# Spreading the last two experts' weights through DRAM instead of by TensorE, with the running sum on VectorE and a new order of the attention slots

## The chip, the cores and the metric

The kernel runs on all 8 cores of one Trainium2 chip, one batch element on each, with the same program and no exchange between cores. The metric is the device time of one launch in microseconds (us), that of the slowest core. In the text, PE is TensorE (PEld its weight loads), DVE is VectorE, ACT is ScalarE, POOL is GpSimd and SP is SyncE, which here only issues transfers.

## What is computed

Each core takes one batch element x of 256 tokens by 128 channels. A modulation vector (SiLU of a condition times a 128 x 768 matrix) gives scales, shifts and two gates. Two attention layers follow, one causal and one full, both with 16 heads of 8 channels, and then a mixture of 8 experts (128 to 512 to 128) with the two best of 8 per token. All is float32.

```python
h = _layernorm(x, axis=-1) * (1 + ca) + sa
x = x + ga * _L0_attn_ref(h, ...)            # causal attention, 16 heads of 8
h = _layernorm(x, axis=-1) * (1 + cb) + sb
x = x + gb * _L0_ffn_ref(h, ...)

# in _L0_ffn_ref, after its own full attention x = x + o @ w_o + b_o:
h = _layernorm(x, ln2_g, ln2_b)
topv, topi = jax.lax.top_k(h @ gate_w + gate_b, 2)
gw = jax.nn.softmax(topv, axis=-1)
ew = jnp.sum(jax.nn.one_hot(topi, E) * gw[..., None], axis=1)     # tokens x 8
hid = jax.nn.relu(jnp.einsum('td,edf->etf', h, W1) + b1[:, None, :])
out_e = jnp.einsum('etf,efd->etd', hid, W2) + b2[:, None, :]
moe = jnp.einsum('etd,te->td', out_e, ew)
return x + moe
```

Every expert is computed for every token; `ew` is zero for the six experts that a token did not choose.

## The kernel before

The program is written by hand, engine by engine, in one block. Each engine works through its own instructions in the order in which they stand, and waits on semaphores for the others.

**The attention layers** (L = 0 and 1) are a list of slots per engine. For each kind of step a table says in which slot it stands: `PE_ROWS` (row scores of a head: queries on partitions, for the row maximum), `PE_PLACE` (the split q and k of a group of four heads are placed for the 32-row strips of the array), `PE_SHIFT` (the maxima are subtracted from the queries), `PE_COLS` (column scores, keys on partitions), `PE_VALUES` (probabilities times values for four heads), `PE_TURN` (transposes of the result), `PE_V_PROJ` (the projection V), `PE_MOD` (the modulation matmul), and the same for ACT (`ACT_EXPS` the exponentials, `ACT_STACK`, `ACT_SPLIT`, `ACT_SHIFT`, `ACT_Y_OUT` copies out of PSUM) and DVE (`DVE_MAX` the row maxima, `DVE_STACK`, `DVE_NORM`, `DVE_GATES`). The function `attention(L)` of each engine walks through its slots. Row scores of head n wait for the maximum of head n - 2, column scores of head n for the exponential of head n - 2. Scores of heads on different strips of the array can run side by side.

**Fillers.** `keep_clock(n)` (L858 to L863) issues matmuls on the bf16 tile `warm`, which is zero, over n units of 128 columns, up to 4 units in one matmul; nobody reads their result. `CLOCK` holds the number of units at nine places: start, behind the first biases, ahead of and behind the projections of layer 0, between the layers, the same two for layer 1, behind layer 1, and ahead of the first expert. `PE_HOLD` holds units ahead of a slot, for each layer, and `TAIL` two more ahead of the last transposes of a layer and ahead of the output projection.

**The experts.** PE computes `up(e)` (W1, 4 blocks by 3 products of split float32, 12 matmuls, L1110) and then `down(e - 1)` (W2, again 12, L1155), for e from 1 to 7. ACT applies the ReLU (L569) and rounds the high part of one half (L576); DVE makes the other parts in `lows` (L797, L801), which are stored in `q_stack` and `k_stack`. The result of an expert lies in PSUM with tokens along the free dimension, so its weights per token, `ew` (tokens on partitions), have to lie as a row copied over all 128 partitions. For this PE turns `ew` (`turn_weights`, L1164), ACT copies it out (`ewT`), and `spread_weights(m)` (L1183) multiplies it by a constant pattern `expert_rows` for experts 2m and 2m + 1, behind `up(e)` for e = 3 to 6. ACT copies the bank into `ew_bc` (L590). DVE weighs the expert's result (`weigh`, L807, into `weighted`, which lies in `probs`). POOL adds up the weighted results of experts 0 to 5 in `moe` (`accumulate`, L347), DVE adds expert 6 (L849) and weighs expert 7 in two halves. Then PE multiplies `moe` and the weighted expert 7 by the diagonal of the gate (L1208), and DVE adds the base and stores.

**Queues.** SP issues all loads and the first half of the output, ACT the load `cols` and the second half of the output.

Of the kernel before, what the change touches and what calls it, by code (L numbers as in the profile page):

```python
# [5 lines left out]
F32 = mybir.dt.float32  # L6
# [8 lines left out]
P = 128  # L15
# [22 lines left out]
PE_ROWS = ({0: 0, 1: 1, 3: 2, 5: 3, 6: 4, 8: 5, 10: 6, 11: 7, 15: 8, 18: 9, 19: 10, 22: 11, 25: 12, 28: 13, 31: 14, 34: 15},  # L38
           {0: 0, 1: 1, 3: 2, 5: 3, 7: 4, 8: 5, 10: 6, 13: 7, 15: 8, 17: 9, 19: 10, 21: 11, 26: 12, 27: 13, 32: 14, 34: 15})
# [17 lines left out]
ACT_STACK = ({2: 1, 4: 2, 12: 3},  # L57
             {3: 1, 5: 2, 7: 3})
ACT_SPLIT = ({3: 0, 8: 1, 16: 2, 23: 3},
             {4: 0, 10: 1, 14: 2, 23: 3})  # L60
ACT_V_OUT = ({5: 0},
             {2: 0})
ACT_SHIFT = ({6: 0, 11: 1, 20: 2, 27: 3},
             {6: 0, 13: 1, 18: 2, 27: 3})
ACT_EXPS = ({7: 0, 9: 1, 10: 2, 13: 3, 14: 4, 15: 5, 18: 6, 19: 7, 22: 8, 24: 9, 26: 10, 28: 11, 29: 12, 30: 13, 31: 14, 32: 15},
            {8: 0, 9: 1, 11: 2, 12: 3, 16: 4, 17: 5, 19: 6, 20: 7, 21: 8, 22: 9, 25: 10, 26: 11, 28: 12, 29: 13, 30: 14, 31: 15})
ACT_MOD = ({17: 0},
           {})
ACT_Y_OUT = ({21: 0, 25: 1, 33: 3},
# [24 lines left out]
def build(nc, io, out):  # L94
# [9 lines left out]
    with ctx:  # L104
# [28 lines left out]
        expert_rows = sb("expert_rows", [2 * E, E, P], F32R)  # L133
# [68 lines left out]
        ew_bc = sb("ew_bc", [P, E, T])  # L202

# [61 lines left out]
        ew_bc_full, ew_bc_done = sem("ew_bc_full"), sem("ew_bc_done")  # L265
# [27 lines left out]
        CONSTS, EARLY_CONSTS = 6, 4  # L293

# [3 lines left out]
        def _(sp):  # L298
# [20 lines left out]
        def _(pool):  # L319
# [21 lines left out]

            def accumulate(e):

                pool.wait_ge(weighted_done, e + 1)
                if e > 1:
                    pool.wait_ge(acc_done, e - 1)
                pool.tensor_tensor(moe[:, :], weighted[:, 0, :] if e == 1 else moe[:, :], weighted[:, e, :], ALU.add).then_inc(acc_done, 1)  # L347

# [46 lines left out]
            pool.tensor_tensor(expert_rows[:, :, :], ident[0:2 * E, 0:E][:, :, None].to_broadcast([2 * E, E, P]),  # L395
# [10 lines left out]
            for e in range(1, E - 2):  # L406
                accumulate(e)
# [449 lines left out]
        def _(pe):  # L857
# [317 lines left out]
            def spread_weights(m):  # L1175
# [4 lines left out]
                if m:  # L1180
                    pe.wait_ge(ew_bc_done, m)
# [95 lines left out]
```

## Time and profile before

| | us |
|---|---|
| median of 3 runs | 109.53 (109.06 to 110.02) |
| the profiled execution | 109.62 |
| its span on the slowest core (core 2) | 106.9 |
| spans of the 8 cores | 106.0 to 106.9 |
| PE busy | 100.0 (94% of the span) |
| DVE busy | 63.0 (59%) |
| ACT busy | 58.7 (55%) |
| POOL busy | 53.4 (50%) |

The span runs from the first to the last instruction of a core; the time of the execution is longer by what lies around it. PE's busy time counts its fillers too, and a matmul's end is modelled, so 94% doesn't mean that PE does useful work for 94% of the time. What counts is the chain that ended last: from the last instruction back, at each step to what released it.

### The profile page before, as it was taken

How to read it: one execution, taken by the hardware profiler on the slowest of the kernel's cores; microseconds unless marked ns; L12 is line 12 of the kernel's file. 1: busy time of each engine (PE TensorE's matmuls, PEld its weight loads, DVE VectorE, ACT ScalarE, POOL GpSimd, SP SyncE). 2: the span in 40 equal slices, each digit the busy share in tenths (PEclk: the TensorE clock that was granted, in tenths of full speed). 3: DMA queues.
4: the chain of work that ended last, by engine and by line, in shares of the span. 5: the costliest groups of instructions: out<-in, count | busy, mean ns of one | idle time of the engine just before them, and what ended most of it. 6: DMA issues, size and time to landing. Idle time of an engine off the chain costs nothing.

```text
span 106.9 us, 2055 instructions; the slowest of 8 cores (106.0 to 106.9 us)
## 1 busy us (share of the span) xinstructions
PE 100.0 (94%) x718; PEld 73.7 (69%) x718; DVE 63.0 (59%) x183; ACT 58.7 (55%) x143; POOL 53.4 (50%) x63
## 2 busy tenths in 40 slices
PE   5899999999999989999999999896999999999991
PEld 1677667757576564566876765373879988899990
DVE  5824756555632458289884463125399866677461
ACT  5736024647675314553394886515696879777700
POOL 6380399942232620799999999980500002421200
PEclk9999999999999999999999999999999999999999
DMA  2899983350000000003270000000000000000001
GB/s 59 177 214 269 314 284 100 126 196 3 0 0 3 6 0 0 3 0 98 98 202 0 0 0 0 6 0 0 0 0 0 9 0 0 0 3 0 0 0 49
DMA packets 3338, 5.93 MB, mean 56 GB/s; under 512 B 624, under 2 KB 2176, under 8 KB 3328
## 3 DMA queue, kind: packets, MB, share of 16 engines
q1 hardware_dynamic: 3040, 5.72, 18.4%
q10 hardware_dynamic: 288, 0.09, 0.3%
q8 instruction: 5, 0.08, 0.3%
q14 instruction: 5, 0.04, 0.1%
HBM read 5.68 MB, written 0.13 MB: 54 GB/s over the span
## 4 chain that ended last, share of the span: by engine, by line
PE 87%; DVE 5%; DMA 2%; ACT 2%; issue 2%; DVEq 0%
PE bank L1155 11%; PE bank L862 10%; PE bank L1110 9%; PE bank L1013 7%; PE bank L951 4%; PE bank L919 4%; PE bank L970 4%; PE bank L989 3%; PE bank L874 3%; PE bank L902 3%; PE bank L986 2%; PE bank L950 2%; PE bank L954 2%; DMA cols<-in_cols 2%; PE bank L1025 2%; PE bank L965 2%
## 5 line engine op out<-in xcount | busy, mean ns | idle before, releaser
L495 ACT ACTIVATE probs<-bank 128x384 f32<-128x384 f32 (+1 forms) x32 | 16.4, 542 | 6.6 <-PE bank L987 5.1
L340 POOL TENSOR_TENSOR W_low<-W,W_high 128x1024 fp32r<-128x1024 f32 x8 | 18.9, 2359 | 0.6
L337 POOL TENSOR_TENSOR W_high<-W,one 128x1024 fp32r<-128x1024 f32 x8 | 15.1, 1891 | 5.0 <-DMA W<-in_experts 5.0
L862 PE MATMUL bank<-warm 128*128 128x512 bf16 (+3 forms) x62 | 16.3, 375 | 1.2 <-DVE warm L598 1.1
L569 ACT ACTIVATE probs<-bank,cols 128x256 f32<-128x256 f32 x32 | 13.3, 466 | 4.8 <-PE bank L1110 4.8
L801 DVE TENSOR_TENSOR k_stack<-probs,q_stack 128x512 fp32r<-128x512 f32 x16 | 11.2, 708 | 5.6 <-ACT q_stack L576 5.4
L697 DVE TENSOR_REDUCE peak<-bank 128x2 f32<-128x512 f32 x16 | 10.5, 688 | 4.0 <-PE bank L955 3.3
L862 PEld LDWEIGHTS bank<-warm 128*128 128x128 bf16 x62 | 5.8, 103 | 6.3 <-DVE warm L598 1.1
L1155 PE MATMUL bank<-q_stack,W_high 128*128 128x256 f32 x32 | 9.7, 304 | 0.1
L1110 PE MATMUL bank<-h_high,W_high 128*128 128x256 f32 x32 | 9.4, 295 | 0.0
L1155 PE MATMUL bank<-q_stack,W_low 128*128 128x256 f32 x32 | 9.0, 282 | 0.0
L1110 PE MATMUL bank<-h_high,W_low 128*128 128x256 f32 x32 | 9.0, 282 | 0.0
L1155 PE MATMUL bank<-k_stack,W_high 128*128 128x256 f32 x32 | 9.0, 281 | 0.0
L1110 PE MATMUL bank<-h_low,W_high 128*128 128x256 f32 x32 | 8.9, 283 | 0.0
L694 DVE TENSOR_REDUCE peak<-bank 128x1 f32<-128x128 f32 x16 | 4.6, 290 | 6.3 <-PE bank L952 6.2
L1013 PE MATMUL bank<-probs,v_pad 128*32 128x256 f32 (+1 forms) x128 | 8.2, 358 | 0.0
L372 POOL TENSOR_SCALAR_AFFINE_SELECT probs<-probs 128x256 f32<-128x256 f32 x12 | 4.6, 408 | 7.1 <-ACT probs L495 7.1
L1155 PEld LDWEIGHTS bank<-q_stack,W_high 128*128 128x128 f32 x32 | 6.0, 189 | 1.2 <-DVE k_stack L801 0.6
L695 DVE TENSOR_REDUCE peak<-bank 128x1 f32<-128x256 f32 x16 | 6.6, 414 | 0.0
L347 POOL TENSOR_TENSOR moe<-moe,probs 128x256 f32<-128x256 f32 x4 | 2.9, 736 | 7.2 <-DVE probs L807 7.0
L347 POOL TENSOR_TENSOR moe<-probs 128x256 f32<-128x256 f32 x1 | 0.7, 727 | 11.6 <-DVE probs L807 11.6
L1110 PEld LDWEIGHTS bank<-h_high,W_high 128*128 128x128 f32 x32 | 6.1, 191 | 0.4 <-ACT h_high L559 0.2
(197 smaller groups left out, 246.6 us busy)
## 6 DMA issues: line engine op xcount, KB each, us to landing
W<-in_experts SPq DMA_DIRECT2D x8, 512.0 KB, 4.9
ew_bc<-in_w_first SPq DMA_DIRECT2D x2, 128.0 KB, 4.1
wmod<-in_L_wmod SPq DMA_DIRECT2D x1, 256.0 KB, 4.2
w_in<-in_w_in SPq DMA_DIRECT2D x1, 192.0 KB, 3.7
w_in<-in_L_ffn_w_qkv SPq DMA_DIRECT2D x1, 192.0 KB, 4.8
rows_bc<-in_rows SPq DMA_DIRECT2D x1, 132.0 KB, 4.0
x_in<-in_x SPq DMA_DIRECT2D x1, 128.0 KB, 2.5
wmod<-in_L_wmod SPq DMA_DIRECT2D x1, 128.0 KB, 3.0
```

Of the source, the lines that this page charges most:

```text
L337: pool.tensor_tensor(W_parts[0][:, e, :], W[:, e % W_RING, :], one[:, 0:1].to_broadcast([P, WIDE]), ALU.mult).then_inc(w_high, 1)
L340: pool.tensor_tensor(W_parts[1][:, e, :], W[:, e % W_RING, :], W_parts[0][:, e, :], ALU.subtract).then_inc(w_low, 1)
L372: ins = pool.affine_select(out=p, in_=p, compare_op=ALU.is_ge, fill=0.0, base=0, pattern=[[0, NT], [1, P]], channel_multiplier=-1)
L495: act.activation(p[:, 0:width], col_bank[n % 2][:, 0:width], ACT.Exp, scale=SCALE).then_inc(cols_free, 1)
L569: act.activation(hb[:, j, :], up_bank[j][:, 0:T], ACT.Relu, bias=cols[:, NV + e * NJ + j:NV + e * NJ + j + 1]).then_inc(hid_done, 1)
L695: dve.tensor_reduce(to[:, 1, :], src[:, P:3 * P], AX.X, ALU.max).then_inc(rows_free, 1)
L697: dve.tensor_reduce(to[:, :, 0], src[:, :].rearrange("p (t k) -> p t k", t=NT), AX.X, ALU.max).then_inc(rows_free, 2)
L801: dve.tensor_tensor(hp[1][:, js, :], hb[:, js, :], hp[0][:, js, :], ALU.subtract).then_inc(low_done, 1)
L862: pe.matmul(ps[:, 0:P * m], warm[:, :], warm[:, None, :].to_broadcast([P, m, P]), start=True, stop=True)
L1013: ins = pe.matmul(values_bank(g)[32 * c:32 * (c + 1), of_queries:T], v_pad[L][:, t, n, :], p[:, at:at + T - of_queries], start=(t == 0), s ...
L1110: return pe.matmul(up_bank[j][:, 0:T], W_parts[wp][:, e, P * j:P * (j + 1)], h3_parts[hp][:, :], start=(p == 0), stop=(p == 2))
L1155: ins = pe.matmul(down_bank[e % DOWN][:, 0:T], W_parts[wp][:, e, DFF + C * j:DFF + C * (j + 1)], hid_p[e % 2][hp][:, j, :], start=(j == 0 ...
```

## The change

1. Experts 6 and 7 no longer get their weights by PE and ACT. SP waits for the step that completes `ew`, stores the two columns of all tokens to a DRAM tensor `ew_rows`, waits for that, and reads them back broadcast over 128 partitions into `ew_far`, which is the place of experts 6 and 7 in `ew_bc`, with the two experts' weights alternating. The fourth `spread_weights` and its copy on ACT go; `expert_rows` has 6 experts.
2. The running sum `moe` moves from POOL (`accumulate`) to DVE, each addition right behind the weighing of its expert.
3. `CLOCK`, `PE_HOLD`, `TAIL` and the slot tables have other numbers.

```diff
-CLOCK = (13, 3, 9, 1, 56, 7, 12, 14, 16)
-PE_HOLD = ({0: 5, 2: 6, 6: 7, 40: 1, 42: 2, 48: 7},
-           {3: 5, 6: 2, 16: 10, 30: 6, 45: 8})
-TAIL = ((5, 0), (16, 0))
+CLOCK = (9, 1, 7, 3, 50, 1, 12, 10, 16)
+PE_HOLD = ({5: 2, 20: 5, 40: 1, 47: 4},
+           {3: 4, 16: 9, 30: 1, 33: 1, 45: 4, 47: 3})
+TAIL = ((8, 4), (11, 2))
...
-PE_V_PROJ = ({2: 0},
-             {2: 0})
-PE_PLACE = ({4: 1, 7: 2, 14: 3},
-            {4: 1, 6: 2, 11: 3})
+PE_PLACE = ({2: 1, 7: 2, 14: 3},
+            {4: 1, 6: 2, 11: 3})
+PE_V_PROJ = ({4: 0},
              {2: 0})
...
-PE_MOD = ({21: 0},
+PE_MOD = ({24: 0},
...
+        ew_far = ew_bc[:, E - 2:E, :].rearrange("p e t -> p (e t)").rearrange("p (t e) -> p t e", e=2)
+        ew_rows = nc.dram_tensor("ew_rows", (1, T, 2), F32, kind="Internal").ap()
...
+        EW_STEPS = 10
...
+            sp.wait_ge(ew_step, EW_STEPS)
+            sp.dma_start(ew_rows[0].rearrange("(t p) e -> p t e", p=P), ew[:, :, E - 2:E]).then_inc(ew_stored, 16)
+            sp.wait_ge(ew_stored, 16)
+            sp.dma_start(ew_far.rearrange("p t e -> p (t e)"),
+                         ew_rows.rearrange("n t e -> n (t e)").to_broadcast([P, T * 2])).then_inc(ew_far_in, 16)
             sp.wait_ge(result_done, 1)
...
-            for e in range(1, E - 2):
-                accumulate(e)
...
-                if 3 <= e < 3 + E // 2:
+                if 3 <= e < 2 + E // 2:
...
             def weigh(e):
                 dve.wait_ge(down_full, e + 1)
-                dve.wait_ge(ew_bc_done, e // 2 + 1)
+                if e < E - 2:
+                    dve.wait_ge(ew_bc_done, e // 2 + 1)
+                    of_e = ew_bc[:, e, :]
+                else:
+                    dve.wait_ge(ew_far_in, 16)
+                    of_e = ew_far[:, :, e - E + 2]
                 for q in (slice(0, P), slice(P, T)) if e == E - 1 else (slice(0, T),):
-                    dve.tensor_tensor(weighted[:, e, q], down_bank[e % DOWN][:, q], ew_bc[:, e, q], ALU.mult).then_inc(weighted_done, 1)
+                    dve.tensor_tensor(weighted[:, e, q], down_bank[e % DOWN][:, q], of_e[:, q], ALU.mult).then_inc(weighted_done, 1)
+                if 1 <= e < E - 1:
+                    dve.wait_ge(weighted_done, e + 1)
+                    if e > 1:
+                        dve.wait_ge(acc_done, e - 1)
+                    dve.tensor_tensor(moe[:, :], weighted[:, 0, :] if e == 1 else moe[:, :], weighted[:, e, :], ALU.add).then_inc(acc_done, 1)
...
-            dve.wait_ge(acc_done, E - 3)
-            dve.wait_ge(weighted_done, E - 1)
-            dve.tensor_tensor(moe[:, :], moe[:, :], weighted[:, E - 2, :], ALU.add).then_inc(acc_done, 1)
             weigh(E - 1)
```

On PE, near the start of layer 0, behind the first row scores (L950 to L952 row scores, L862 fillers, L926 the projection V, L919 the placing of group 1), the order before is:

```order
L862 MATMUL bank<-warm 128x512
L862 MATMUL bank<-warm 128x256
L926 MATMUL bank<-w_in,hT 128x128 x2
L950 MATMUL bank<-mask_qk,ident_bf 128x2x128
L951 MATMUL bank<-k_stack,q_stack 128x128
L952 MATMUL bank<-k_stack,q_stack 128x256
L919 MATMUL bank<-part_q_high,place_q_high 128x256
L919 MATMUL bank<-part_q_low,place_q_low 128x256
L919 MATMUL bank<-part_k_high,place_k_high 128x256
L919 MATMUL bank<-part_k_low,place_k_low 128x256
```

In the changed kernel, whose lines are 4 further down there (L923 the placing, L954 to L956 row scores, L930 V, L866 fillers), the same place reads:

```order
L923 MATMUL bank<-part_q_high,place_q_high 128x256
L923 MATMUL bank<-part_q_low,place_q_low 128x256
L923 MATMUL bank<-part_k_high,place_k_high 128x256
L923 MATMUL bank<-part_k_low,place_k_low 128x256
L954 MATMUL bank<-mask_qk,ident_bf 128x2x128
L955 MATMUL bank<-k_stack,q_stack 128x128
L956 MATMUL bank<-k_stack,q_stack 128x256
L930 MATMUL bank<-w_in,hT 128x128 x2
L866 MATMUL bank<-warm 128x256
```

The placing has moved to the front, V behind the row scores, and of 6 filler units 2 are left, in another place.

On PE, in the middle of layer 0, the modulation matmul (L1033) stands before the change behind column scores 3 (L986, L987) and ahead of row scores 11 and column scores 4 and 5:

```order
L986 MATMUL bank<-q_shift,k_stack 128x256
L987 MATMUL bank<-q_shift,k_stack 128x128
L1033 MATMUL bank<-wmod,silu_bc 128x512
L950 MATMUL bank<-mask_qk,ident_bf 128x2x128
L951 MATMUL bank<-k_stack,q_stack 128x128
L952 MATMUL bank<-k_stack,q_stack 128x256
L986 MATMUL bank<-q_shift,k_stack 128x256
L987 MATMUL bank<-q_shift,k_stack 128x128
L986 MATMUL bank<-q_shift,k_stack 128x256
L987 MATMUL bank<-q_shift,k_stack 128x128
```

In the changed kernel it (L1037) stands behind column scores 5 (L990, L991) and ahead of row scores 12 (L954 to L956) and column scores 6:

```order
L990 MATMUL bank<-q_shift,k_stack 128x256
L991 MATMUL bank<-q_shift,k_stack 128x128
L1037 MATMUL bank<-wmod,silu_bc 128x512
L954 MATMUL bank<-mask_qk,ident_bf 128x2x128
L955 MATMUL bank<-k_stack,q_stack 128x128
L956 MATMUL bank<-k_stack,q_stack 128x256
L990 MATMUL bank<-q_shift,k_stack 128x256
L991 MATMUL bank<-q_shift,k_stack 128x128
```

So it has moved back past row scores 11 and column scores 4 and 5.

On DVE, in the loop over the experts, at expert 4 (L801 and L797 are `lows`, L807 a weighing), the order before is:

```order
L801 TENSOR_TENSOR k_stack<-probs,q_stack 128x512
L797 CAST q_stack<-probs 128x512
L801 TENSOR_TENSOR k_stack<-probs,q_stack 128x512
L807 TENSOR_TENSOR probs<-bank,ew_bc 128x256 x2
L801 TENSOR_TENSOR k_stack<-probs,q_stack 128x512
```

In the changed kernel (L798 and L794 `lows`, L809 weighing, L814 the running sum) it reads:

```order
L798 TENSOR_TENSOR k_stack<-probs,q_stack 128x512
L794 CAST q_stack<-probs 128x512
L798 TENSOR_TENSOR k_stack<-probs,q_stack 128x512
L809 TENSOR_TENSOR probs<-bank,ew_bc 128x256
L814 TENSOR_TENSOR moe<-moe,probs 128x256
L809 TENSOR_TENSOR probs<-bank,ew_bc 128x256
L814 TENSOR_TENSOR moe<-moe,probs 128x256
L798 TENSOR_TENSOR k_stack<-probs,q_stack 128x512
```

Behind each weighing there is now an addition, ahead of the next expert's `lows`.

## Rows read from the trace of the kernel before

**Rows 1.** The page: its head, PE's granted clock by slices, the chain's shares

```profile
span 106.9 us, 2055 instructions; the slowest of 8 cores (106.0 to 106.9 us)
...
PEclk9999999999999999999999999999999999999999
...
PE 87%; DVE 5%; DMA 2%; ACT 2%; issue 2%; DVEq 0%
```

**Rows 2.** The chain in order of time (start us, us, what), experts 5 to 7

```profile
96.29 0.43 PE bank L1183 x2
96.72 1.62 PE bank L1155 x12
98.34 1.44 PE bank L1110 x12
99.78 1.44 PE bank L1155 x12
```

**Rows 3.** The chain at the start and between the layers

```profile
3.68 2.08 PE bank L874 x4
...
7.35 0.96 PE bank L862 x3
8.31 1.22 PE bank L902 x4
...
40.49 3.02 PE bank L862 x14
```

**Rows 4.** The chain in layer 0

```profile
11.99 0.43 PE bank L862 x2
...
14.64 0.55 PE bank L862 x2
...
24.68 0.37 PE bank L986
...
26.45 0.06 PE bank L986
```

**Rows 5.** The timeline in layer 0 (start, us, engine, line, operation), ACT and PE's weight loads

```profile
14.11 0.47 ACT L466 ACTIVATE k_stack<-bank,cols 128x256 fp32r<-128x256 f32 x1 [3.20 <-PE bank L919]
...
24.66 0.18 PEld L986 LDWEIGHTS bank<-q_shift,k_stack 32*128 32x128 f32 x1 [0.18 <-ACT probs L495]
```

**Rows 6.** The chain in layer 1, two fillers

```profile
50.01 0.28 PE bank L862
...
70.00 0.86 PE bank L862 x4
```

**Rows 7.** The timeline between the layers and in layer 1, DVE and ACT

```profile
42.96 0.35 DVE L617 TENSOR_SCALAR xn<-f,mean_var,rstd 128x128 f32<-128x128 f32 x1 [0.28 <-ACT rstd L423]
...
66.83 1.09 ACT L495 ACTIVATE probs<-bank 128x512 f32<-128x512 f32 x2 [0.37 <-PE bank L990]
...
70.28 0.22 DVE L714 TENSOR_TENSOR y_norm<-bank,y_inv 128x64 f32<-128x64 f32 x1
```

**Rows 8.** The timeline of the experts, DVE and POOL

```profile
83.03 0.18 DVE L830 TENSOR_TENSOR ew<-picked 128x16 f32<-128x16 f32 x1
...
93.36 0.97 DVE L801 TENSOR_TENSOR k_stack<-probs,q_stack 128x512 fp32r<-128x512 f32 x1 [0.94 <-ACT q_stack L576]
...
96.85 0.69 DVE L801 TENSOR_TENSOR k_stack<-probs,q_stack 128x512 fp32r<-128x512 f32 x1 [1.11 <-ACT q_stack L576]
...
100.34 0.69 DVE L801 TENSOR_TENSOR k_stack<-probs,q_stack 128x512 fp32r<-128x512 f32 x1 [1.27 <-ACT q_stack L576]
...
102.65 0.42 DVE L849 TENSOR_TENSOR moe<-moe,probs 128x256 f32<-128x256 f32 x1
103.51 0.49 DVE L807 TENSOR_TENSOR probs<-bank,ew_bc 128x128 f32<-128x128 f32 x2 [0.43 <-PE bank L1155]
...
92.17 1.61 POOL L347 TENSOR_TENSOR moe<-moe,probs 128x256 f32<-128x256 f32 x2 [2.42 <-DVE probs L807]
```

**Rows 9.** DMA issues: size, us from issue to landing

```profile
rows_bc<-in_rows SPq DMA_DIRECT2D x1, 132.0 KB, 4.0
```

More of the change, by code:

```diff
@@ L56 @@
             {0: 0, 1: 1})
[L57 to L61, printed above, removed]
-             {2: 0})
-ACT_SHIFT = ({6: 0, 11: 1, 20: 2, 27: 3},
+ACT_STACK = ({2: 1, 4: 2, 9: 3},
+             {2: 1, 5: 2, 7: 3})
+ACT_SPLIT = ({3: 0, 7: 1, 16: 2, 23: 3},
+             {3: 0, 10: 1, 14: 2, 23: 3})
+ACT_SHIFT = ({5: 0, 12: 1, 20: 2, 26: 3},
              {6: 0, 13: 1, 18: 2, 27: 3})
-ACT_EXPS = ({7: 0, 9: 1, 10: 2, 13: 3, 14: 4, 15: 5, 18: 6, 19: 7, 22: 8, 24: 9, 26: 10, 28: 11, 29: 12, 30: 13, 31: 14, 32: 15},
+ACT_EXPS = ({6: 0, 8: 1, 11: 2, 13: 3, 14: 4, 15: 5, 18: 6, 19: 7, 22: 8, 24: 9, 25: 10, 28: 11, 29: 12, 30: 13, 31: 14, 32: 15},
             {8: 0, 9: 1, 11: 2, 12: 3, 16: 4, 17: 5, 19: 6, 20: 7, 21: 8, 22: 9, 25: 10, 26: 11, 28: 12, 29: 13, 30: 14, 31: 15})
+ACT_V_OUT = ({10: 0},
+             {4: 0})
 ACT_MOD = ({17: 0},
            {})
-ACT_Y_OUT = ({21: 0, 25: 1, 33: 3},
+ACT_Y_OUT = ({21: 0, 27: 1, 33: 3},
              {15: 0, 24: 1, 32: 3})
@@ L73 @@
            {0: 0, 1: 1})
-DVE_MAX = ({2: 0, 3: 1, 4: 2, 6: 3, 8: 4, 9: 5, 10: 6, 11: 7, 12: 8, 13: 9, 15: 10, 16: 11, 17: 12, 18: 13, 19: 14, 20: 15},
+DVE_MAX = ({2: 0, 4: 1, 5: 2, 6: 3, 7: 4, 8: 5, 10: 6, 11: 7, 12: 8, 13: 9, 15: 10, 16: 11, 17: 12, 18: 13, 19: 14, 20: 15},
            {2: 0, 3: 1, 4: 2, 6: 3, 8: 4, 9: 5, 10: 6, 11: 7, 12: 8, 14: 9, 15: 10, 16: 11, 17: 12, 18: 13, 19: 14, 20: 15})
-DVE_STACK = ({5: 1, 7: 2, 14: 3},
+DVE_STACK = ({3: 1, 9: 2, 14: 3},
              {5: 1, 7: 2, 13: 3})
-DVE_NORM = ({21: 0, 24: 1, 28: 2, 29: 3},
+DVE_GATES = ({21: 0, 23: 1, 24: 2, 26: 3, 27: 4},
+             {})
+DVE_NORM = ({22: 0, 25: 1, 29: 2, 30: 3},
             {21: 0, 22: 1, 24: 2, 25: 3})
-DVE_GATES = ({22: 0, 23: 1, 26: 2, 27: 3, 30: 4},
-             {})
-DVE_LAST_Y = ({25: 0},
+DVE_LAST_Y = ({28: 0},
               {23: 0})
@@ L132, in build @@
         table = sb("table", [P, NT])
-        expert_rows = sb("expert_rows", [2 * E, E, P], F32R)
+        expert_rows = sb("expert_rows", [2 * E, E - 2, P], F32R)
         place = {name: sb(f"place_{name}", [P, HEADS, 32], F32R) for name in COPIES_OF}
@@ L340, in split_expert @@
                 pool.tensor_tensor(W_parts[1][:, e, :], W[:, e % W_RING, :], W_parts[0][:, e, :], ALU.subtract).then_inc(w_low, 1)
[L342 to L347, printed above, removed]
             def clear_values(L):
@@ L394, in _ @@
                 split_expert(e)
-            pool.tensor_tensor(expert_rows[:, :, :], ident[0:2 * E, 0:E][:, :, None].to_broadcast([2 * E, E, P]),
-                               ident[0:2 * E, E:2 * E][:, :, None].to_broadcast([2 * E, E, P]), ALU.add).then_inc(consts, 1)
+            pool.tensor_tensor(expert_rows[:, :, :], ident[0:2 * E, 0:E - 2][:, :, None].to_broadcast([2 * E, E - 2, P]),
+                               ident[0:2 * E, E:2 * E - 2][:, :, None].to_broadcast([2 * E, E - 2, P]), ALU.add).then_inc(consts, 1)
             pool.iota(iota_e[:, :], pattern=[[1, E]], base=0, channel_multiplier=0,
@@ L585, in _ @@
                     act.activation(ewT[:, :], turn_bank[0:2 * E, 0:T], ACT.Copy).then_inc(ewT_done, 1)
-                if 3 <= e < 3 + E // 2:
+                if 3 <= e < 2 + E // 2:
                     m = e - 3
                     act.wait_ge(ew_bc_full, m + 1)
-                    act.activation(ew_bc[:, 2 * m:2 * m + 2, :], turn_bank[:, :].rearrange("p (e t) -> p e t", e=2),
-                                   ACT.Copy).then_inc(ew_bc_done, 1)
+                    act.activation(ew_bc[:, 2 * m:2 * m + 2, :], turn_bank[:, :].rearrange("p (e t) -> p e t", e=2), ACT.Copy).then_inc(ew_bc_done, 1)
             act.wait_ge(result_done, 2)
@@ L1169, in second_biases @@
                 pe.wait_ge(b2_gated, 1)
-                pe.wait_ge(ew_bc_done, E // 2)
+                pe.wait_ge(ew_bc_done, E // 2 - 1)
                 pe.wait_ge(hid_done, (E - 1) * NJ + 1)
@@ L1179, in spread_weights @@
                     pe.wait_ge(consts, CONSTS)
-                if m:
+                else:
                     pe.wait_ge(ew_bc_done, m)
@@ L1188, in _ @@
                 up(e)
-                if 3 <= e < 3 + E // 2:
+                if 3 <= e < 2 + E // 2:
                     spread_weights(e - 3)
```

12 lines of the change are left out of this document (6 added, 6 removed).

## The prediction

> **What bounds the kernel now.** I read the page first: the slowest core's span is 106.9 us, and the chain that ended last is 87% PE [rows 1]. The profiled execution took 109.62 us, so 2.7 us lie around its span. The median of the three runs shown is 109.53, 0.09 below the profiled one. Then the chain in order of time, stage by stage, always with one question: is PE's next piece of work released by PE itself, or by another engine? In the experts (from 75 us) PE runs without a break, one expert after the other [rows 2]. In the first attention layer PE is also last nearly everywhere, and fillers (L862, matmuls on a tile of zeros whose result nobody reads) stand in the chain like work [rows 4]. In the second layer DVE and ACT come last at several points. Last, the timeline of DVE, ACT and POOL, to see what follows when PE comes earlier.
>
> A filler unit is 128 columns. In the chain, 14 fillers of 4 units take 3.02 us at 40 us, so a unit is 0.054 us; at 7.35 us 9 units take 0.96 us, 0.107 each [rows 3]. TensorE runs at 2.4 GHz there and at 1.2 GHz here, though the page grants its clock nine tenths or more in every slice [rows 1].
>
> **The change, part by part.**
>
> *Experts, PE.* Of four spreads (two matmuls, 0.43 us) the last goes. The down product behind it takes 1.62 us, one without a spread ahead of it 1.44 [rows 2]. The removal is worth 0.43 + (1.62 - 1.44) = 0.61 us; 0.43 if only the matmuls count. I take 0.61, the difference that the rows show. ACT loses one copy, which no one on the path waited for.
>
> *Experts, the broadcast.* The weights of all experts are ready behind the step at 83.03, so at 83.2 us [rows 8]. SP, which has nothing else to do by then, stores 2 KB of them to DRAM, waits, and reads 256 KB back over the partitions. No row shows this pair; nearest is the broadcast of 132 KB to all partitions, 4.0 us to landing among other loads [rows 9]. Twice that for the read and once for the store is 12 us, an estimate: in place at 95.2. The weighing of expert 6 needs it, behind the down product that ends at 99.78 + 1.44 = 101.22 [rows 2], or 100.6 after the change. Cost 0, with 5 us to spare; past that, each us late costs one. Behind the wait on SP's queue stands only the first half of the output, at the very end.
>
> *Experts, DVE.* It takes over POOL's five additions. The one it has now is 0.42 us. From the start of the first `lows` of expert 7 (100.34) to the end of that addition (103.07) it is 2.73 us, and just this is an expert's cost on DVE after the change [rows 8]. PE needs 2 x 1.44 = 2.88 us for an expert without a spread, 3.49 with one, so DVE fits. Tightest is expert 7: the `lows` of 6 start at 96.85, DVE is free at 99.58, those of 7 are due at 100.34 - 0.61 = 99.73. Margin 0.15 us. With expert 4 come two weighings and two additions, 0.9 us more, and end about when the next `lows` start (93.36); what these make is wanted by the down product at 96.72. Cost 0, bounds 0 and 0.2 us (0.1 more for an addition's wait, twice).
> One row runs the other way: the `lows` at 93.36 take 0.97 us and the others 0.69, while POOL adds from 92.17 to 93.78 [rows 8]. With POOL's additions this should go. The Trainium skill, "SBUF — State Buffer", section "Who interferes with whom", has it as a rule: only the port pair shared by VectorE and GpSimd contends, as an exclusive lock. By that rule DVE gets back the 0.28 us of this one row, and the sum stays as it is; the trace agrees (0.97 against 0.69).
>
> *Experts, the weighing of 7.* It lies on the path, in two halves, 0.49 us together [rows 8], and now reads its weights with a step of two elements. No row shows such a read. Bounds 0 and, at half rate, 0.5 us; I take 0, as neither the number of elements nor their type changes.
>
> *First layer, PE.* Ahead of V, 6 units cost 0.43 us of the chain; ahead of row scores 4, 7 units cost 0.55, though the k_stack they wait for was there at 14.58, before they began [rows 4, 5]. Now the placing of group 1 moves ahead of row scores 2, in the place of the first filler, and of the second 2 units stay (0.15 with their start): 0.98 - 0.15 = 0.83. New are 5 units at slot 20: -0.27. 2 units at slot 42 go: +0.11. Column scores 6 wait for ACT (weight load at 24.66) and cost 0.37 us of chain; those of 7, run beside row scores on other rows of the array, cost 0.06 [rows 4, 5]. The modulation matmul moves from ahead of row scores 11 to between column scores 5 and row scores 12, so ACT catches up meanwhile: +0.3. 4 new units ahead of the last values: -0.1, the rest hides behind ACT's last exponential. Sum 0.87; I take 0.75, as DVE's first stack copy now delays its row maxima by 0.4 us and some of that may return as a wait. Bounds 0 (each filler taken out becomes a wait) and 1.05.
>
> *Between the layers.* 56 units become 50. They end at 40.49 + 3.02 = 43.51 [rows 3], the normalised x is there at 42.96 + 0.35 = 43.31 [rows 7]. With the time for the wait that is 0.05 us, bounds 0 and 0.2.
>
> *Second layer.* 2 units go ahead of placing group 2: 0.07 of their 0.1 [rows 6]. At 67 us, 8 units become 4, but the last values end by exponential 15, ready at 66.83 + 1.09 = 67.92 [rows 7]: 0. The tail's 16 units become 11: they end at 70.86, y_norm at 70.50 [rows 6, 7], so 0.16 of the 0.27. The holds of 10 and 6 (now 9 and 1) stand ahead of waits for ACT and DVE: 0. Sum 0.23, bounds 0 and 0.4.
>
> *Start.* The 13 units ahead of the DMA of cols hide in its wait. Behind it 3 become 1 and 9 become 7, at 0.107 us: up to 0.43. But the clock rises while the first projections run (L902 x4, 1.22 us); if it rises when it did, work moved ahead of that runs at half rate and half is left: 0.2. Bounds -0.2 and 0.43.
>
> *Sum.* 0.61 + 0.75 + 0.05 + 0.23 + 0.2 = 1.84. From 109.62: 107.78; set against the median of 109.53: 107.7.
>
> **The rivals.**
>
> *Fillers become waits.* PE is early, but DVE's row maxima and ACT's exponentials set the pace. For it: in the second layer this is so at 67 us [rows 7]. Against: in the first the chain steps from PE to PE. Then the spread and 0.1 remain: 109.53 - 0.7 = 108.8. Chance 0.19.
>
> *The clock (slower).* PE has less to do at the start, between the layers and behind them; its clock rises later, or falls once. The price is in the start: from 3.68 us into the first projections at 8.31 PE is slow, some 5 us, and half of that is lost, 2.5 us [rows 3]. One such stretch takes back all of the gain (109.53 - 1.84 + 2.5 = 110.2), two make 112.7; level is 3.7 us of slow work, over 1% slower begins at 5.9. Against it: the gaps grow by 6 units, 0.3 us, at most. Chance 0.08. The Trainium skill, "TensorE: Matmul & The Clock Gate", section "What's actually happening", speaks for this rival: "the default state is throttled, and activity releases the throttle". The start agrees (0.107, later 0.054 us a unit).
>
> *DVE binds the experts.* With 0.25 us more for each addition, the `lows` of 7 come 0.1 late and the last addition 0.3; a strided read at half rate adds 0.5: 107.7 + 0.9 = 108.6. Against: the addition at 102.65 has its 0.42. A broadcast that comes after 100.6 belongs here too. Chance 0.09.
>
> **How the numbers follow.** Forecast 0.64, fillers as waits 0.19, DVE 0.09, clock 0.08. The bounds of the terms added up go from a loss of 0.5 us to a gain of 2.7; they won't all fall on one side, so the forecast's own range is 107.0 to 108.5. To hold 8 in 10 it reaches past the rival with the waits: 107.0 to 109.0. About 1% (1.1 us) can be told from no change. Below 108.4: nearly all of the forecast and part of the DVE case, 0.7. Above 110.6: most of the clock case, 0.06. The rest 0.24.
>
> **What would show it.** Right: three spreads in the chain, and 2.88 us from the `up` of expert 6 to that of 7; the first `lows` of each expert still released by ACT; the stretch from the first row scores to the first layer's statistics shorter by 0.7 us; the broadcast landed by 95 us. Wrong: idle time of PE ahead of row or column scores where fillers stood; 128 columns at 0.107 us after the first projections; DVE's weighing of 6 waiting for a DMA; the last weighing above 0.6 us.

## The result and the profile after

The changed kernel takes 108.07 us (median of 4 runs, 107.84 to 108.29) against 109.48 us for the kernel before (median of 4, 109.06 to 110.02). The ratio is 0.985, its 95% interval 0.981 to 0.988: faster by 1.4 us, where 1.84 was forecast. Here and below, medians and ranges are of all executions, while ratios leave out, on both sides, slow ones (over 1.5% above the fastest of the same kernel, or one half of the chip over 1% longer at a lower clock). The profiled execution took 108.29 us, with 106.2 us of span on the slowest core (core 5) against 106.9 [rows 1].

The program is the same on all cores, so each span can be cut into stages by the start times of the same instructions (that of the first one of its kind; the chains further down cut a matmul's start at the end of the one before it, so their times differ by up to 0.25 us). The lengths agree between the cores to 0.02 us unless the text says otherwise:

| stage, from start to start | before | after | forecast of the change |
|---|---|---|---|
| span's start to first row scores (mean of 8 cores) | 10.19 | 10.30 | -0.2 |
| first row scores to statistics of layer 0 | 29.00 | 28.30 | -0.75 |
| to the first transposes of layer 1 | 3.79 | 3.79 | -0.05 |
| to the last transposes of layer 1 | 27.25 | 27.17 | with the next: -0.23 |
| to the statistics of layer 1 | 1.64 | 1.69 | |
| first down product to output product | 24.05 | 23.45 | -0.61 |

One core is an exception: core 0 took 28.55 us for layer 0 in the changed kernel, 0.25 too long; experiments 5, 9 and 10 come to it. Otherwise the stages fall by 1.33 us; from the statistics of layer 1 to the first down product it is 6.91 us before and after, and behind the output product 3.6. On the slowest core of this execution the first row scores start 0.58 us later than on the slowest one of before (11.24 against 10.66), and 1.33 - 0.58 = 0.75 is the fall of the slowest span (106.9 to 106.2 us, rounded). The medians fall by 1.41.

The page of after, head, clock and chain (it answers [rows 1]):

```profile
span 106.2 us, 2029 instructions; the slowest of 8 cores (104.4 to 106.2 us)
...
PEclk9999999999999999999999999999999999999999
...
PE 79%; DVE 9%; ACT 3%; DMA 3%; issue 3%; DVEq 0%
```

PE's share of the chain fell from 87% to 79% and DVE's rose from 5% to 9%: where fillers have gone, the chain now goes at several places through DVE (in layer 1 through `peak`, the row maxima, at 48.00 and 48.74 us). The chain of core 5 in the experts (start us, us, what; it answers [rows 2]):

```profile
92.63 0.43 PE bank L1187 x2
93.06 1.62 PE bank L1159 x12
94.68 1.44 PE bank L1114 x12
96.12 1.44 PE bank L1159 x12
97.56 1.44 PE bank L1114 x12
```

The third spread, at 92.63, is the last, and from the `up` of expert 6 (94.68) to that of 7 (97.56) it is 2.88 us, as forecast. The same chain from the start into layer 1 (it answers [rows 3, 4, 6]):

```profile
8.28 1.83 PE bank L906 x4
...
11.25 0.26 PE bank L954
...
16.91 0.32 PE bank L969
...
21.74 0.42 PE bank L866 x2
...
43.32 0.42 PE bank L898 x2
...
49.82 0.74 PE bank L923 x4
...
51.07 0.32 PE bank L969
```

The rows of before that these are held against, of the same chain on core 2 (L950 is the first row scores, L965 the subtraction of maxima, L894 the first transposes of layer 1, L919 the placing of group 2):

```profile
10.72 0.21 PE bank L950
...
16.94 0.31 PE bank L965
...
43.52 0.36 PE bank L894 x2
...
50.30 0.48 PE bank L919 x4
...
51.22 0.32 PE bank L965
```

The first projections (L906) still see the clock rise: 1.83 us, against 1.22 on core 2 before. In layer 0, from the first row scores (11.25) to the first subtraction of maxima (L969, 16.91) it is 5.66 us in the chain, and before it was 6.22; by the starts of the instructions it is 5.60 against 6.20, within 0.01 on all cores. The five new units at 21.74 are in the chain.

DVE in the experts (start, us, then the idle time ahead and what ended it; it answers [rows 8]):

```profile
92.75 0.43 DVE L814 TENSOR_TENSOR moe<-moe,probs 128x256 f32<-128x256 f32 x1
93.19 0.69 DVE L798 TENSOR_TENSOR k_stack<-probs,q_stack 128x512 fp32r<-128x512 f32 x1
...
99.56 0.69 DVE L798 TENSOR_TENSOR k_stack<-probs,q_stack 128x512 fp32r<-128x512 f32 x1 [0.21 <-ACT q_stack L574]
...
101.36 0.42 DVE L809 TENSOR_TENSOR probs<-bank,ew_bc 128x256 f32<-128x256 f32 x1
102.73 0.49 DVE L809 TENSOR_TENSOR probs<-bank,ew_bc 128x128 f32<-128x128 f32 x2 [0.50 <-PE bank L1159]
```

An addition is 0.43 us. The first `lows` of expert 7 (99.56) still waits for ACT, with 0.21 us to spare (0.15 forecast). The `lows` at 93.19, which took 0.97 beside POOL's additions, takes 0.69. The weighing of 7 with its stride of two elements takes 0.49, as without, and that of 6 (101.36) shows no idle time ahead of it. SP's issues on core 5:

```profile
83.07 0.38 SPq L318 DMA_DIRECT2D ew_rows<-ew  x1
89.24 0.33 SPq L320 DMA_DIRECT2D ew_bc<-ew_rows  x1
```

and the two transfers' time from issue to landing, read and store (it stands beside [rows 9]):

```profile
DMA to landing us min/median/max: 5.9/6.0/6.2
```

The 2 KB store took 6.2 us, and the read 5.9, to 95.2 us. On the other cores the read landed at 94.0 to 95.5 us.

### The profile page after: what moved, and what is told of

It is laid out like the page before. It is cut to its first block, busy times and chain, and to the rows that moved or that the text cites. A ratio compares the mean times of both kernels' runs of the same rounds, so it can differ in the third digit from the quotient of the medians.

```text
span 105.5 us, 2029 instructions; the slowest of 8 cores (104.4 to 106.2 us)
## 1 busy us (share of the span) xinstructions
PE 96.9 (92%) x705; PEld 71.5 (68%) x705; DVE 64.8 (61%) x188; ACT 58.3 (55%) x142; POOL 49.4 (47%) x58
## 4 chain that ended last, share of the span: by engine, by line
PE 80%; DVE 9%; ACT 3%; issue 3%; DMA 3%; DVEq 0%
PE bank L1159 11%; PE bank L1114 10%; PE bank L1017 8%; PE bank L866 5%; PE bank L955 4%; PE bank L974 4%; PE bank L923 3%; PE bank L993 3%; PE bank L906 3%; DMA cols<-in_cols 3%; PE bank L954 2%; PE bank L990 2%; PE bank L969 2%; PE bank L958 2%; PE bank L878 2%
## 5 line engine op out<-in xcount | busy, mean ns | idle before, releaser
L866 PE MATMUL bank<-warm 128*128 128x512 bf16 (+3 forms) x51 | 13.9, 365 | 1.1 <-DVE warm L595 1.1
L798 DVE TENSOR_TENSOR k_stack<-probs,q_stack 128x512 fp32r<-128x512 f32 x16 | 11.0, 691 | 2.9 <-ACT q_stack L574 2.6
L866 PEld LDWEIGHTS bank<-warm 128*128 128x128 bf16 x51 | 5.0, 102 | 5.0 <-DVE warm L595 1.1
L1017 PE MATMUL bank<-probs,v_pad 128*32 128x256 f32 (+1 forms) x128 | 8.3, 358 | 0.0
L372 POOL TENSOR_SCALAR_AFFINE_SELECT probs<-probs 128x256 f32<-128x256 f32 x12 | 4.6, 412 | 5.3 <-ACT probs L493 5.2
L709 DVE RECIPROCAL y_inv<-bank 128x8 f32<-128x8 f32 x8 | 1.7, 207 | 8.2 <-PE bank L1029 8.2
L974 PE MATMUL bank<-ident,peak 128*128 128x128 f32 x32 | 6.2, 299 | 0.0
## 6 DMA issues: line engine op xcount, KB each, us to landing
ew_bc<-ew_rows SPq DMA_DIRECT2D x1, 256.0 KB, 10.2
```

Of the source, the lines that this page charges most:

```text
L798: dve.tensor_tensor(hp[1][:, js, :], hb[:, js, :], hp[0][:, js, :], ALU.subtract).then_inc(low_done, 1)
L866: pe.matmul(ps[:, 0:P * m], warm[:, :], warm[:, None, :].to_broadcast([P, m, P]), start=True, stop=True)
L974: ins = pe.matmul(turn_bank[:, P * t:P * (t + 1)], peak[g % 2][:, t, :, :].rearrange("p c w -> p (c w)"), ident[:, :], start=False, stop=T ...
L1017: ins = pe.matmul(values_bank(g)[32 * c:32 * (c + 1), of_queries:T], v_pad[L][:, t, n, :], p[:, at:at + T - of_queries], start=(t == 0), s ...
```

## The experiments

The experiments were timed in three groups (1 to 4, 5 to 8, 9 to 12), each beside the kernel before on the same chip. Its median was 109.8, 109.9 and 109.8 us in them (23, 17 and 10 runs). Stages come from one profiled execution of each.

**1. The slots alone** (the kernel before with the new tables, old experts)

```diff
-CLOCK = (13, 3, 9, 1, 56, 7, 12, 14, 16)
+CLOCK = (9, 1, 7, 3, 50, 1, 12, 10, 16)
...
-PE_MOD = ({21: 0},
+PE_MOD = ({24: 0},
```

> The kernel before with the changed numbers of CLOCK, PE_HOLD, TAIL and all slot tables, and with the experts as before. If the two parts add up, the stretch from the first row scores to the first layer's statistics is 28.3 us as in the changed kernel (29.0 before), the span of a core is about 0.7 us below before, and the ratio is 0.993. Rival: the order only pays together with the experts' part, then no gain. If the smaller amount of filler at the start delays the clock, the first row scores come no earlier than before, though up to 0.43 us of filler at half rate is gone.

Measured 109.4 us, ratio 0.994 (0.990 to 0.997). The stages: 28.3 (on seven of the cores; core 0 took 29.98, see experiment 5), 3.79, 27.17, 1.69, and 24.05 for the experts. So the tables give all of the change in the layers and none in the experts, -0.73 us in all. By the ratio the launch gained 0.69 us, by the medians of all executions only 0.4, since two random parts were in the way: core 0's layer 0, and the output (see experiment 6).

**2. The experts alone** (the changed kernel with the tables of before)

```diff
-CLOCK = (9, 1, 7, 3, 50, 1, 12, 10, 16)
+CLOCK = (13, 3, 9, 1, 56, 7, 12, 14, 16)
...
-PE_MOD = ({24: 0},
+PE_MOD = ({21: 0},
```

> The kernel before in its slots and fillers, with the last spread through DRAM and the running sum on DVE. Theory: 0.61 us less from the first down product to the output product, nothing else changed: ratio 0.9945. Rival (DVE binds the experts): less than 0.4 us, with lows released by DVE itself.

Measured 109.48 us, ratio 0.996 (0.993 to 1.000). Layers as before (29.00, 27.25, 1.64), experts 23.44: -0.61. The two halves add up stage by stage: 0.73 + 0.61 = 1.34 of 1.33. By the launches' own ratios the halves would give 0.990, and the whole was 0.985; with errors of 0.004 on each half that is no sure difference.

**3. The old start**

```diff
-CLOCK = (9, 1, 7, 3, 50, 1, 12, 10, 16)
+CLOCK = (13, 3, 9, 1, 50, 1, 12, 10, 16)
```

> The changed kernel with the first four numbers of CLOCK as before (13, 3, 9, 1), so 4 units more ahead of the first load, 2 more behind the first biases, 2 more ahead of the first projections and 2 fewer behind them. My step in the prediction (less filler gives 0.2 us at the start): this kernel is 0.2 us slower than the changed one. Rival (the fillers bring the clock up sooner and so pay for themselves): the same time or up to 0.3 us faster, the mean start of row scores over the 8 cores at or below that of the changed kernel (10.3 us).

Measured 108.22 us, ratio 0.987 (0.983 to 0.992), not told apart from the changed kernel. The first row scores start at 10.00 us in the mean over the cores, with 26 units in `CLOCK`'s first four places instead of 20, and at 10.30 in the changed kernel. Over all profiles of this study it is 10.20 for eight executions with the new start (10.01 to 10.48) and 10.12 for five with the old (10.00 to 10.19). The units taken out gave nothing. The same executions show where it went. From PE's first matmul behind the load `cols` to the first projections it is 4.12 us with the new start and 4.31 with the old, so 0.19 was gained. From there to the first row scores it is 2.65 and 2.43, so 0.22 was lost again, all of it in the first four projections (L906), which take 1.35 us and 1.13 in the mean from their first start to that of the next matmul (at 2.4 GHz throughout they take 1.10).

**4. The running sum back on POOL** (weights still through DRAM)

```diff
-                if 1 <= e < E - 1:
-                    dve.wait_ge(weighted_done, e + 1)
...
+            for e in range(1, E - 2):
+                accumulate(e)
```

> The changed kernel with the additions of experts 1 to 5 back on POOL. Theory (the move of the sum is free and brings nothing): same time as the changed kernel within 0.1 us of span, the experts' stretch 23.45 us as there; the lows at expert 5 again near 0.97 us. Rival (DVE's load costs or POOL's additions hold DVE up): the experts' stretch differs by more than 0.1 us.

Measured 107.88 us, ratio 0.983 (0.979 to 0.987); experts 23.45 us, as with the sum on DVE (core 2 took 28.94 us for layer 0, see experiment 5). On core 0:

```profile
93.02 0.97 DVE L807 TENSOR_TENSOR k_stack<-probs,q_stack 128x512 fp32r<-128x512 f32 x1 [0.94 <-ACT q_stack L583]
```

The 0.97 us are back while POOL adds (91.83 to 93.44), and cost nothing: it is the row that the Trainium skill's rule ("SBUF — State Buffer", "Who interferes with whom") told to go, and the trace agrees both ways. So the move of the sum is worth nothing here, and costs nothing.

**5. Without the 5 units at slot 20 of layer 0**

```diff
-PE_HOLD = ({5: 2, 20: 5, 40: 1, 47: 4},
+PE_HOLD = ({5: 2, 40: 1, 47: 4},
```

> The changed kernel without its 5 filler units at slot 20 of layer 0 (ahead of row scores 10). Theory of the prediction (these units lie on the chain, 5 x 0.054 = 0.27 us): the stretch from the first row scores to the statistics of layer 0 goes from 28.30 to 28.03 us on every core. Rival (the fillers stand in a wait for DVE's row maxima or ACT's exponentials, which comes back as idle time of TensorE): 28.25 to 28.35 us. The time of the launch follows by the same amount, 108.0 down to 107.8.

Measured 108.5 us, ratio 0.985 (0.982 to 0.989). Layer 0 is 28.16 to 28.19 us on six cores: the units cost 0.12, not 0.27. Core 6 shows why, in its chain:

```profile
21.01 0.29 DVE peak L691
21.30 0.34 DVE peak L692
...
21.69 0.28 PE bank L954
```

The row scores at 21.69 now wait for a row maximum; the units had covered that. But cores 3 and 7 took 28.37 and 28.95 us. The chain of core 7:

```profile
6.50 9.06 DMA W<-in_experts
15.63 1.90 POOL W_high L345
17.61 2.37 POOL W_low L348
...
24.26 0.73 POOL probs L372 x2
25.12 1.48 PE bank L1017 x16
```

From 6.50 to 25 us it doesn't go through PE at all. The first expert's weights land at 15.6 us, POOL splits two experts, and only then masks the probabilities (L372) that the first weighted values (L1017) want. That was in none of my terms. How late POOL's first split starts behind the first row scores decides it. In 12 core executions of kernels with the new slots and two early splits this lag was 5.1 us or more, and layer 0 took the lag plus 23.25 to 23.28 us in every one: 5.30 and 28.55 on core 0 of the changed kernel, 5.68 and 28.95 here, 6.73 and 29.98 in experiment 1. The kernel before had such lags too. On its core 7 the first row scores start at 9.74 us and the split at

```profile
15.43 1.89 POOL L337 TENSOR_TENSOR W_high<-W,one 128x1024 fp32r<-128x1024 f32 x1 [7.75 <-DMA W<-in_experts]
```

The lag is 5.69 us, and layer 0 took 28.98, no longer than on the other cores. Its own 29.00 us hid the path, and the shorter layer 0 brought it out.

**6. Without the units of the second layer and the tails**

```diff
-           {3: 4, 16: 9, 30: 1, 33: 1, 45: 4, 47: 3})
-TAIL = ((8, 4), (11, 2))
+           {3: 4, 16: 9, 30: 1, 45: 4, 47: 3})
+TAIL = ((8, 0), (11, 0))
```

> The changed kernel without the 1 unit at slot 33 of layer 1 and without the 4 and 2 units ahead of the output projections. Theory (the 0.23 us forecast for the second layer was mostly given back by these new units, which stand in the chain at 61.27 and 71.37 us): from the first projection of layer 1 to its last transposes 27.17 becomes 27.10 or less, from there to the statistics 1.69 becomes 1.58 to 1.64; layer 0 stays within 0.1 of 28.30 (its 4 units wait behind nothing, or cost up to 0.2 of that). Rival (ACT's and DVE's copies ahead of the projection end last anyway): 27.17 and 1.69 stay as they are.

27.14 and 1.69 us: 0.03 gained, and layer 0 stays. The theory fell, as the units in question cost next to nothing. On core 0, where the two units stood ahead of the output projection (L1088), a wait has come in their place:

```profile
69.54 0.45 PE bank L1079 x4
69.99 0.09 issue
70.08 0.70 PE bank L1088 x4
```

The launch took 109.31 us, ratio 0.995 (0.992 to 0.998), slower than the changed kernel though no stage up to the output product is longer (core 7 aside, with the late load of experiment 5). What is longer is the landing of one half of the output on some cores. Core 7, the issues of the output:

```profile
DMA to landing us min/median/max: 1.6/2.6/3.6
```

Core 4 has 1.6 us for both halves. Where one takes this long, the stage from the output product to the end is 4.9 to 5.7 us instead of 3.63: on three cores here, on four each in the profiles of experiments 1 and 2, on none in the profile of the changed kernel above. Why some programs have it more often stays open.

**7. The modulation matmul early, as before**

```diff
-PE_MOD = ({24: 0},
+PE_MOD = ({21: 0},
```

(row scores 11 and column scores 4 and 5 stand one slot later)

> The changed kernel with the modulation matmul back ahead of row scores 11 and column scores 4 and 5, as it stood before. Theory of the prediction (moved behind column scores 5 it gives ACT the time to catch up, worth 0.3 us): layer 0 goes from 28.30 to 28.60 us. Rival (one matmul of 512 columns costs the chain the same wherever it stands): 28.25 to 28.35 us. Everything behind layer 0 stays.

Measured 108.49 us, ratio 0.986 (0.983 to 0.990). Layer 0 is 28.73 us on all cores: the move is worth 0.44, more than the 0.3 forecast.

**8. All of 3, 5 and 6 together**

```diff
-CLOCK = (9, 1, 7, 3, 50, 1, 12, 10, 16)
-PE_HOLD = ({5: 2, 20: 5, 40: 1, 47: 4},
-           {3: 4, 16: 9, 30: 1, 33: 1, 45: 4, 47: 3})
-TAIL = ((8, 4), (11, 2))
+CLOCK = (13, 3, 9, 1, 50, 1, 12, 10, 16)
+PE_HOLD = ({5: 2, 40: 1, 47: 4},
+           {3: 4, 16: 9, 30: 1, 45: 4, 47: 3})
+TAIL = ((8, 0), (11, 0))
```

> The changed kernel with the old start (13, 3, 9, 1 units), without the 5 units at slot 20 of layer 0, the 1 unit at slot 33 of layer 1 and the second fillers of both tails. If the effects add up: the first row scores at 10.0 us in the mean over the cores (10.3 in the changed kernel), layer 0 28.03, layer 1 27.10, its tail 1.6, in all 0.3 to 0.7 us under the changed kernel's 108.0 to 108.1: 107.5. If the fillers only fill waits: 107.9 to 108.1.

Measured 109.09 us, ratio 0.988 (0.982 to 0.993). Stages 28.17, 27.15 and 1.69 as the parts say, but core 7 took 28.97 for layer 0 (its expert load landed at 16.35 us), and two cores had the long output. The 107.5 us expected for the sum of the parts did not come. The best stages didn't make the best launch.

**9. One expert split early instead of two**, with 3 and 5

```diff
-SPLITS_EARLY = 2
+SPLITS_EARLY = 1
```

> The changed kernel with the old start (13, 3, 9, 1 units), without the 5 units at slot 20 of layer 0, and with the split of expert 1's weights on GpSimd (4.25 us, L345 and L348) moved from ahead of the masks of layer 0 to behind layer 0. Theory (in layer 0 GpSimd's masks of the probabilities come behind two splits and behind the load of the expert weights that lands between 13 and 15.6 us, and on a core where it lands last the weighted values wait for them: 28.95 instead of 28.17 us on core 7 of the run without the units at slot 20): now no core shows more than 28.25 us for layer 0, the first masks start by 21 us, and the splits of the other experts still come ahead of TensorE. Time 107.6, 0.4 under the changed kernel run beside it. Rival (the one core had another cause): again one core in 8 to 16 with 28.7 or more. A loss is possible if the splits now end behind the first product of an expert: the experts' stretch above 23.5 us.

Layer 0 is 28.16 to 28.19 us on all eight cores. Core 2 shows the edit at work: its first split starts as late as in the disturbed cases, 5.41 us behind its first row scores (10.17), which by the sum of experiment 5 would have made 28.67 us. POOL's timeline:

```profile
15.58 1.89 POOL L345 TENSOR_TENSOR W_high<-W,one 128x1024 fp32r<-128x1024 f32 x1 [7.52 <-DMA W<-in_experts]
17.55 2.38 POOL L348 TENSOR_TENSOR W_low<-W,W_high 128x1024 fp32r<-128x1024 f32 x1
19.88 0.77 POOL L372 TENSOR_SCALAR_AFFINE_SELECT probs<-probs 128x256 f32<-128x256 f32 x2
```

The masks start at 19.88 and layer 0 took 28.17. Without the edit, the split of core 3 in experiment 5 started 5.1 us behind the first row scores, and layer 0 took 28.37; on core 7 it was 5.7 us and 28.95. The experts stay at 23.45. The launch: 108.34 us, ratio 0.984 (0.980 to 0.989), the same as the changed kernel within the error and not the 107.6 us expected; one core with a long output (5.41 us) set the profiled one.

**10. The changed kernel again**, beside 9

> The changed kernel itself, beside the others on the same chip: 108.07 as before, between 107.8 and 108.4; stages 28.30, 3.79, 27.17, 1.69 and 23.45 us.

Measured 108.15 us (108.0 to 109.02), ratio 0.985 (0.983 to 0.988), stages as foretold on seven cores. Core 3 took 29.54 for layer 0, 1.24 us too long, and 4.79 from the output product to the end, 1.2 too long; it set the launch of 109.02. Its chain:

```profile
6.50 9.68 DMA W<-in_experts
...
16.25 1.90 POOL W_high L345
```

So the changed kernel has this path too, on 2 of the 16 cores in its two profiles: here the split starts 6.28 us behind the first row scores (9.97), and 6.28 + 23.26 is 29.54.

**11. Four experts' weights through DRAM**

```diff
-            sp.dma_start(ew_rows[0].rearrange("(t p) e -> p t e", p=P), ew[:, :, E - 2:E]).then_inc(ew_stored, 16)
+            sp.dma_start(ew_rows[0].rearrange("(t p) e -> p t e", p=P), ew[:, :, E - 4:E]).then_inc(ew_stored, 16)
...
-                if 3 <= e < 2 + E // 2:
+                if 3 <= e < 1 + E // 2:
```

> The changed kernel with the weights of experts 4 and 5 through DRAM too: the store is 4 KB, the read 512 KB, and a second spread goes from TensorE (-0.61 us). The weighing of expert 4 wants it at about 94 us. Theory A (the prediction's estimate: the time goes by the size, twice the read): store some 6 us and read 11 to 19 us, in place at 100 to 108 us, so DVE waits 6 us or more ahead of the weighing of 4, the parts of expert 6 and 7 wait behind it, and the experts' stretch becomes 29 us or more. Theory B (it is nearly all latency): in place by 96 to 97 us, the wait is 2 to 3 us, and the stretch 25 to 26 us. Either way the launch is slower than the changed kernel by nearly what it is late: each us late costs one.

Both theories, of a longer wait, were wrong, and so was the sign. The experts take 22.94 us on every core: 0.51 less again. On core 1:

```profile
81.40 0.38 SPq L318 DMA_DIRECT2D ew_rows<-ew  x1
83.00 0.33 SPq L320 DMA_DIRECT2D ew_bc<-ew_rows  x1
```

and the two transfers' time from issue to landing, store and read:

```profile
DMA to landing us min/median/max: 1.6/4.4/7.2
```

The store of 4 KB took 1.6 us (so on four cores, 2.3 to 3.6 on the others), the read of 512 KB 7.2 (5.2 to 7.7 on all): in place at 90.2, 3 us ahead of the weighing of 4. Store and read together took 7.7 to 9.3 us on the eight cores, against 12.1 to 13.1 in the changed kernel: twice the bytes came sooner than half of them. DVE, from the same core:

```profile
93.33 0.61 DVE L809 TENSOR_TENSOR probs<-bank,ew_bc 128x256 f32<-128x256 f32 x1
...
97.50 0.68 DVE L798 TENSOR_TENSOR k_stack<-probs,q_stack 128x512 fp32r<-128x512 f32 x1
```

The price is in the stride: a weighing that reads every fourth element takes 0.61 us, not 0.42, and the `lows` of 7 at 97.50 starts with no idle time ahead of it: DVE is late itself, which would account for the 0.10 missing from 0.61. The single launch took 108.85, with the long output on four cores, and POOL's path on three (28.51 to 28.84 us for layer 0); the four cores without it had spans of 104.0 to 105.1 us. By its stages this version beats both kernels; as a launch it was timed once only, so that stays open.

**12. No units at the start** (and none at slot 5)

```diff
-CLOCK = (9, 1, 7, 3, 50, 1, 12, 10, 16)
-PE_HOLD = ({5: 2, 20: 5, 40: 1, 47: 4},
+CLOCK = (0, 0, 0, 0, 50, 1, 12, 10, 16)
+PE_HOLD = ({20: 5, 40: 1, 47: 4},
```

> The changed kernel with no filler units at the start (0, 0, 0, 0) and none at slot 5 of layer 0. Theory (TensorE's clock rises after it has been kept busy, so units taken out ahead of the rise delay it): 128 columns still cost 0.107 us behind the first projections, the first row scores start at 10.3 us or later in the mean over the cores though 17 units (up to 1.8 us) are out of the way. Rival (the prediction's 'half is left'): each unit taken out gives half of its 0.107 us, the first row scores at 9.5 to 9.8 us in the mean.

128.59 us. The first row scores start at 10.53 us in the mean, and three cores have spans of 125.4 to 126.3 us, layer 0 alone 47.2 to 48.0. The chain of core 6:

```profile
7.63 2.04 PE bank L906 x4
...
36.16 0.53 PE bank L974 x2
...
57.00 0.85 PE bank L1079 x4
...
60.84 2.84 PE bank L866 x13
```

Four projections take 2.04 us (1.10 on core 7, where the clock had risen), two L974 0.53 instead of 0.27, four L1079 0.85 instead of 0.45: TensorE ran at 1.2 GHz from the start through the whole of layer 0, with PE busy all the time by the profile, which models the ends of matmuls (5.00 of 5.00 us from 9 to 14, 10.00 of 10.00 in each stretch up to 54). At 60.84, between the layers, the 50 units take 2.84 us, 0.057 each: 2.4 GHz. The granted clock was 1.00 in every one of these stretches, so that column doesn't show this level; durations do. On cores 3, 4 and 7 it had risen by the first projections, and layer 0 took 28.21 us; on cores 0 and 1 soon behind them (28.72 and 28.82). The theory held in its number (no sooner than 10.3 us); that the low level could last through all of layer 0 was in neither expectation.

## Why the prediction held, and where it missed

*Experts, -0.61:* measured -0.60, with the second half of the term (1.62 against 1.44) confirmed. Its zero costs held: DVE's additions, the stride of two, the wait on the broadcast. The broadcast was in place at 95.2 on core 5, as forecast, but the split of that estimate was wrong: 4 for the store and 8 for the read, measured 2.8 to 6.9 and 5.5 to 10.2 over the cores. And the time does not go by size (experiment 11), so the agreement of the sum was luck. That the move of the sum is free, and the spread gives all of the 0.6, is shown by experiment 4.

*First layer, -0.75:* measured -0.70, out of terms that were off both ways. The units and the placing at the front: forecast 0.83, measured 0.60 to the first subtraction of maxima. The units at slot 20: 0.27 against 0.12. The modulation matmul: 0.3 against 0.44. The 0.12 taken off for returning waits stood for the first of these. These three come to 0.92. On the way through the layer the lead over before is 0.77 us at the third subtraction of maxima, 0.86 at the third transposes, and 0.70 at the end. So 0.16 is given back at the last values, ahead of which the four new units stand (forecast 0.1); the 0.15 between 0.92 and 0.77 is not explained, as the other moves in the tables were not tried one by one. That a shorter layer brings out POOL's path stood nowhere in the prediction.

*Between the layers, -0.05:* measured 0. The term held the modelled end of the fillers (43.51) against the normalised x (43.31). But the transposes start at 43.45, 0.14 us behind that x, and in the changed kernel too (43.32, with x at 43.18). So x released them before as well, and the six units were not in the way.

*Second layer, -0.23:* measured -0.03; this term failed. Without the two units ahead of placing group 2, it starts 49.82 - 43.32 = 6.50 us behind the first transposes in the chain, 50.30 - 43.52 = 6.78 before (by the instructions' starts only 6.51 against 6.60). But the subtraction of maxima behind it (L969) starts at 7.69 us, and before at 7.71. Row scores 5 ahead of it wait for DVE's maximum of head 3, which ends 7.21 us behind the first transposes (50.52, with the transposes at 43.31) and 7.22 before (50.67 and 43.45):

```profile
49.83 0.69 DVE L694 TENSOR_REDUCE peak<-bank 128x2 f32<-128x512 f32 x1
...
49.98 0.69 DVE L697 TENSOR_REDUCE peak<-bank 128x2 f32<-128x512 f32 x1
```

(the first line is of the changed kernel, core 5, the second of before, core 2). The five units of the tail did give 0.14 of their 0.16: from the transposes of the last values to the last transposes it is 0.97 us, and 1.11 before. But the former come 0.06 later, and 0.05 is lost behind the latter. Three of the new units of this layer, which the prediction didn't name, cost 0.03 (experiment 6). In the second layer the rival "fillers become waits" was right in the main.

*Start, -0.2:* measured +0.1, +0.08 over all profiles; this step failed. Half of each unit's time was to be left. That much, 0.19 us, is there at the first projections, and the slower projections behind them take it back (experiment 3). The prediction also left out that the six units ahead of the first row scores became three (in the chain 0.33 us before, 0.16 after); that gave nothing either. I had a later rise of the clock as a rival, with 2.5 us as its price. Experiment 12 shows it at 19 to 20 us on three of eight cores. In the changed kernel the later rise cost what the units had given, and no more.

The measured 108.07 lies within the range, 0.4 us above the 107.7 forecast. By the stages and the start the terms missed by 0.6 us together: 0.3 at the start, 0.2 in the second layer, 0.05 each in layer 0 and between the layers. By the medians it is 0.43; the rest is within what the launches scatter.

## What to carry to other kernels

Ask of each filler, separately, what PE would wait for in its place: here those of slot 20 gave back less than half of their length, those of the second layer and the start next to nothing, and those at the front of layer 0, with the placing moved ahead, some seven tenths. Once the main chain is shortened, look for the longest side chain with a random start, in the profile of before: it may be hidden there by a few hundredths of a microsecond. Here it was load, split and mask on POOL, and one constant took it off the path. When the launch is the slowest of eight cores, read the stages and not the launch: its random parts (start, load, output) were larger than every edit here.

## What the hardware showed that was not expected

- In the profiles of the changed kernel and of experiment 11, a store of 2 KB to DRAM took 2.8 to 6.9 us until its semaphore, one of 4 KB with twice the piece per token 1.6 to 3.6. The read of 512 KB that followed took 5.2 to 7.7 us, that of 256 KB 5.5 to 10.2. Whether the piece of 8 bytes or the moment made the difference wasn't tried.
- VectorE read float32 with a step of 8 bytes at no cost (0.42 us for 128x256), and with one of 16 bytes at 0.61.
- TensorE stayed at 1.2 GHz for some 50 us, in which the profile shows it busy nearly without a break, on three cores (four projections 2.04 us, against 1.10), once the units at the start were gone, while it rose on the five others by the first part of layer 0. What decides it between cores of one launch stays open.
